# Six chunks of the last row group interleaved with the second group's chunks in a graph layer on eight cores

### Which function is being tuned?

```python
deg = clip(sum(adj, axis=1, keepdims=True) + 1.0, 1.0, None)     # adj: 8192 x 8192 of 0 and 1, float32
h_neigh = (adj @ X + X) / deg                                    # X: 8192 x 64, float32
z = concatenate([X, h_neigh], axis=1) @ W + b                    # W: 128 x 64
out = relu(z)
out = out / maximum(norm(out, axis=1, keepdims=True), 1e-12)
result = layernorm(X + out, axis=-1)
```

### What does the change do?

The last group's 64 steps come in 17 chunks instead of 18 (only the last 4 steps are still cut in two). Six of its chunks, 24 steps, are placed behind chunks 4, 6, 8, 10, 12 and 14 of the second group, in the order of the transfers and of TensorE; the other 40 steps follow the second group. The second group's `neighbour_part` comes behind the second of these (8 steps; before, 4), its `degrees` behind the fifth (20 steps, as before). `start_last`, which opens the last group's accumulation, moves from chunk 23 to chunk 19, and `SUMS_TO` counts the chunks that VectorE adds.

```diff
--- before.py
+++ after.py
@@ -17,7 +17,9 @@
 
 
 GROUPS = (4, 3, 1)
-STEPS = ((4,) * 16, (4,) * 16, (2, 2) + (4,) * 14 + (2, 2))
+STEPS = ((4,) * 16, (4,) * 16, (4,) * 15 + (2, 2))
+
+EARLY_AFTER = (4, 6, 8, 10, 12, 14)
 LAST = len(GROUPS) - 1
 BASE = [sum(GROUPS[:g]) for g in range(len(GROUPS))]
 X_PARTS = 8
@@ -32,10 +34,10 @@
 TRANSPOSE_OWN_AT, SELF_PART_AT = 2, 3
 TURN_AT = (4, 5, 7, 9, 11, 12, 14, 16)
 PRODUCT_AT = (5, 6, 8, 10, 12, 13, 15, 17)
-START_LAST_AT = 23
-
-NEIGHBOURS_AT = (None, 2, 1)
-DEGREES_AT = (None, 2, 5)
+START_LAST_AT = 19
+
+NEIGHBOURS_AT = (None, 2, len(EARLY_AFTER) + 1)
+DEGREES_AT = (None, 2, len(EARLY_AFTER) + 4)
 ENDING_AT = 4
 assert sum(GROUPS) == OWN and all(sum(s) == NB for s in STEPS) and max(GROUPS) * P <= BANK
 assert GROUPS[LAST] == 1 and PART * D <= BANK and OWN <= PART
@@ -57,19 +59,31 @@
         self.landing = 16 * (index // SLOTS + 1)
 
 
+def plan_order():
+    order, early = [], 0
+    for g in range(LAST):
+        for number in range(len(STEPS[g])):
+            order.append((g, number))
+            if g == LAST - 1 and number in EARLY_AFTER:
+                order.append((LAST, early))
+                early += 1
+    return order + [(LAST, number) for number in range(early, len(STEPS[LAST]))]
+
+
 def plan_chunks():
     chunks, at = [], 0
-    for g, steps in enumerate(STEPS):
-        for number, s in enumerate(steps):
-            chunks.append(Chunk(len(chunks), g, number, sum(steps[:number]), s, at))
-            at += chunks[-1].width
+    for g, number in plan_order():
+        chunks.append(Chunk(len(chunks), g, number, sum(STEPS[g][:number]), STEPS[g][number], at))
+        at += chunks[-1].width
     return chunks
 
 
 CHUNKS = plan_chunks()
 SLOT_WIDTH = max(c.width for c in CHUNKS)
 GROUP_END = [1 + max(c.index for c in CHUNKS if c.group == g) for g in range(len(GROUPS))]
-SUMMED = GROUP_END[LAST - 1]
+
+
+SUMS_TO = [sum(c.group < LAST for c in CHUNKS[:i + 1]) for i in range(len(CHUNKS))]
 
 
 HIDDEN_STEPS = ("DEG", "Z", "EPS_DEG", "M", "Y", "EPS_M", "STATS", "MOMENTS", "INV_STD", "SHIFT")
@@ -189,7 +203,7 @@
                 if c.index >= SLOTS:
 
                     sp.wait_ge(chunk_multiplied, c.index - SLOTS + 1)
-                    sp.wait_ge(chunk_summed, min(c.index - SLOTS + 1, SUMMED))
+                    sp.wait_ge(chunk_summed, SUMS_TO[c.index - SLOTS])
                 src = adj[c.at * P:(c.at + c.width) * P].rearrange("(p n) -> p n", p=P)
                 sp.dma_start(ring[:, c.slot, 0:c.width], src).then_inc(chunk_landed[c.slot], 16)
 
@@ -297,7 +311,7 @@
                     nc.vector.tensor_tensor(to, src[:, 0:half], src[:, half:c.width], ALU.add).then_inc(chunk_summed, 1)
                 else:
 
-                    dve.wait_ge(chunk_summed, c.index)
+                    dve.wait_ge(chunk_summed, SUMS_TO[c.index] - 1)
                     nc.vector.tensor_tensor(part[:, :], part[:, :], src, ALU.add).then_inc(chunk_summed, 1)
 
             def fold_sums(g):
@@ -306,7 +320,7 @@
                     width = (SUM_STEPS >> f + 1) * GROUPS[g] * P
                     if f == 0:
 
-                        dve.wait_ge(chunk_summed, GROUP_END[g])
+                        dve.wait_ge(chunk_summed, SUMS_TO[GROUP_END[g] - 1])
                     else:
 
                         dve.wait_ge(sums_folded, g * FOLDS + f)
@@ -410,7 +424,9 @@
             ending = (take_degree, linear, take_norm, residual, take_stats, take_moments, invert_std, normalise)
             nc.vector.memset(xT[D:D + 1, :, :], 1.0).then_inc(ones_set, 1)
 
-            for c in CHUNKS[0:SUMMED]:
+            for c in CHUNKS:
+                if c.group == LAST:
+                    continue
                 add_chunk(c)
                 if c.number + 1 == len(STEPS[c.group]):
                     fold_sums(c.group)
```

### What did one profiled run look like?

The page is one execution under the profiler, slowest core; times in us unless marked ns, Lnnn a source line. Parts: engine busy times, 40 slices in busy tenths (PEclk is TensorE's granted clock), DMA queues, the critical chain, the costliest instruction groups (busy, mean ns, idle before and its releaser), DMA issues.

```text
span 123.2 us, 2048 instructions; the slowest of 8 cores (119.2 to 123.2 us)
## 1 busy us (share of the span) xinstructions
PE 89.2 (72%) x744; PEld 51.9 (42%) x744; DVE 73.1 (59%) x90; ACT 21.4 (17%) x58; POOL 1.0 (1%) x9
## 2 busy tenths in 40 slices
PE   0000078899999999999999999978645599394810
PEld 0000022486464544456454558633112248394810
DVE  2000033777777777777789668989956695144052
ACT  0001400031203122220312330400204000044100
POOL 3000000000000000000000000000000000000000
PEclk9999999999999999999999999999999999959586
DMA  2998999999999999999999999999999999981200
GB/s 74 285 258 252 332 330 335 330 354 338 359 330 338 338 364 327 340 346 367 340 340 341 342 331 360 327 323 365 295 317 329 298 341 340 326 274 41 75 5 13
DMA packets 7786, 36.11 MB, mean 293 GB/s; under 512 B 992, under 2 KB 1760, under 8 KB 5600
## 3 DMA queue, kind: packets, MB, share of 16 engines
q1 hardware_dynamic: 7632, 35.92, 86.9%
q10 hardware_dynamic: 144, 0.07, 0.4%
HBM read 35.72 MB, written 0.26 MB: 292 GB/s over the span
## 4 chain that ended last, share of the span: by engine, by line
DMA 67%; PE 10%; DVE 8%; issue 6%; SPq 5%; ACT 1%; DVEq 0%; ACTq 0%
DMA ring<-adj 67%; PE last_ps L442 8%; SPq L194 5%; DVE sums L301 4%; PE hT_ps L431 1%; DVE sums L297 1%; DVE sums L313 1%; PE zn_ps L513 0%; PE deg_ps L527 0%; ACT hT L247 0%; SPq L187 0%; DVE out_sb L402 0%; ACT std L259 0%; DVE z L340 0%; DVE y L374 0%
## 5 line engine op out<-in xcount | busy, mean ns | idle before, releaser
L431 PE MATMUL hT_ps<-ring,x_sb 128*64 128x512 f32 (+1 forms) x256 | 55.6, 560 | 24.0 <-DMA ring<-adj 24.0
L301 DVE TENSOR_TENSOR sums<-sums,ring 128x2048 f32<-128x2048 f32 (+1 forms) x28 | 56.7, 2024 | 17.7 <-DMA ring<-adj 17.5
L431 PEld LDWEIGHTS hT_ps<-ring,x_sb 128*64 128x64 f32 x256 | 18.6, 138 | 47.3 <-issue 41.0
L297 DVE TENSOR_TENSOR sums<-ring 128x1024 f32<-128x1024 f32 (+1 forms) x4 | 4.3, 1089 | 15.3 <-DMA ring<-adj 15.3
L442 PE MATMUL last_ps<-xw,ring 128*64 128x65 f32 x256 | 11.3, 265 | 2.0 <-issue 2.0
L442 PEld LDWEIGHTS last_ps<-xw,ring 128*64 128x64 f32 x256 | 11.0, 179 | 2.4 <-issue 2.1
L460 PEld LDWEIGHTS last_ps<-identity,x_sb 128*128 128x128 f32 x64 | 7.7, 191 | 6.3 <-issue 6.3
L476 PEld LDWEIGHTS z_self_ps<-w_neigh_pair,x_pairs 128*128 128x128 f32 x64 | 7.8, 191 | 4.7 <-issue 4.7
L460 PE MATMUL last_ps<-identity,x_sb 128*128 128x128 f32 x64 | 9.3, 288 | 0.0
L476 PE MATMUL z_self_ps<-w_neigh_pair,x_pairs 128*128 128x128 f32 x64 | 9.1, 285 | 0.0
L241 ACT ACTIVATE xw<-z_self_ps 128x512 f32<-128x512 f32 x8 | 4.8, 599 | 19.0 <-PE z_self_ps L476 19.0
(11 more groups left out here) (43 smaller groups left out, 32.2 us busy)
## 6 DMA issues: line engine op xcount, KB each, us to landing
ring<-adj SPq DMA_DIRECT2D x16, 1024.0 KB, 32.0
ring<-adj SPq DMA_DIRECT2D x16, 768.0 KB, 28.1
ring<-adj SPq DMA_DIRECT2D x14, 256.0 KB, 11.9
x_sb<-x SPq DMA_DIRECT2D x1, 2048.0 KB, 10.5
ring<-adj SPq DMA_DIRECT2D x4, 128.0 KB, 15.4
out<-out_sb SPq DMA_DIRECT2D x1, 224.0 KB, 4.2
params_sb<-params ACTq DMA_DIRECT2D x1, 64.0 KB, 10.7
out<-out_sb SPq DMA_DIRECT2D x1, 32.0 KB, 1.5
```

The lines of the kernel that those rows point to most:

```text
L297: nc.vector.tensor_tensor(to, src[:, 0:half], src[:, half:c.width], ALU.add).then_inc(chunk_summed, 1)
L301: nc.vector.tensor_tensor(part[:, :], part[:, :], src, ALU.add).then_inc(chunk_summed, 1)
L431: last = nc.tensor.matmul(hT_ps[g][half * D:(half + 1) * D, 0:c.cols], x_sb[:, j, :], ring[:, c.slot, s * c.cols:(s + 1) * c.cols], start= ...
```

### How fast was the old version?

| | us |
|---|---|
| median of 3 runs (lowest to highest) | 124.35 (123.24 to 125.13) |
| the profiled execution: time / span of its slowest core (5) | 124.79 / 123.2 |
| spans of the 8 cores | 119.2 to 123.2 |
| busy TensorE / VectorE / ScalarE (share of the span) | 89.2 (72%) / 73.1 (59%) / 21.4 (17%) |
| chain that ended last: transfers of adj / TensorE / VectorE | 67% / 10% / 8% |
| HBM read, mean rate over the span | 35.72 MB, 292 GB/s (some 340 GB/s from 20 to 80 us) |
| store of 224 KB / of 32 KB, issue to landing | 4.2 / 1.5 |

### What did the forecast say?

The adjacency stream bounds the kernel until about 110.8 us, then late TensorE sets the end. Moving 24 of 64 steps out of its tail gains 0.6 to 3.3 us: 124.35 - 2.0 = 122.3 us, range 120.2 to 124.3.

### What happened to the run time?

The kernel now needs 1.2% more time.

| | before | after |
|---|---|---|
| median of 13 runs (lowest to highest), us | 124.58 (123.24 to 126.11) | 125.79 (124.84 to 126.77) |
| ratio to the kernel before, 95% interval | | 1.0121 (1.0078 to 1.0164) |
| span of the slowest core in the profiled execution, us | 123.2 (core 5) | 124.2 (core 3) |

A forecast was written before the change was run, and what follows sets the result against it.

The forecast's parts named there:

- TensorE's lateness: On TensorE after the stream's end: it works off the last group until 117.63 us, 6.8 us late, and sets the end.
- two pauses: On TensorE in the last group's tail: stops of 2.12 and 1.99 us that no wait explains, slow records behind each.
- the sum: At the kernel's end: it comes forward by 0.6 to 3.3 us, taken as 2.0, so 124.35 - 2.0 = 122.3 us.
- the path that the prediction held to be done in time: Second group's ending, ahead of the last group's on VectorE: 7.3 us from degrees to store, VectorE free at 114 to 116.6 us.
- a gain of 0.6 to 3.3 us: At the kernel's end: how far it was to come forward; 2.0 us was taken.
- Its last products: Second group on TensorE: last chunk lands 4.6 us later, so products start near 104.5 instead of 99.89 us.
- The degrees: Second group's degrees: expected at 108 to 110.5 us, where they stood at 107.28 us before.
- The slower rival: Both pauses ahead of second group's degrees, store from 119.3 us taking 4.2 us: 125.5 us; slower by over 2% 0.06.
- the first pause hides: TensorE's pause next to the second group's end may hide behind the stream; then TensorE ends near 114 to 115 us.
- The stream's end: Adjacency transfers: the last chunk lands at about 110.8 us, unchanged, since the change moves no bytes.
- the place in the program that the prediction gave them: TensorE's pauses, tied to program, not data: first next to the second group's end, second before the last 55 records.

### Why was the prediction wrong?

- **The main cause.** The change slows the kernel by 1.2% (ratio 1.0121) because the second group's ending has become the path to the end. This ending is the chain of small steps on VectorE and ScalarE that turns the group's products into output; from its first step, the degree, to its last on VectorE, the shift, it takes about 6 us. With six chunks of the last group ahead of it in the stream, the second group's last products start 6.2 us later in the two profiled executions (medians of the eight cores, 99.4 to 105.6), its degree 3.8 us later (a pause of 1.5 to 2.4 us that stood ahead of it on TensorE is gone) and its shift at 116.7 instead of 112.8 us. VectorE takes the last group's first step only behind that shift, so this step moved from 114.7 to 116.9 us, though TensorE had finished the last group at 114.9. Leaving this ending out took 2.1% from the changed kernel (ratio 1.0121 to 0.9906; by the medians of all runs 125.79 to 124.75 us) and nothing from the kernel before (1.0053, interval 0.9993 to 1.0112). In the kernel before without this ending the last group's first step, which there waits for TensorE alone, stood at 115.8 us in the median; against that the 116.9 us of the changed kernel are 1.1 us more, close to the 1.2 us of the measured times.

- **The step that failed.** The forecast was 122.3 us (120.2 to 124.3); the kernel took 125.79. The prediction took TensorE's lateness as the thing that sets the end, 6.8 us behind the stream, and read it off the slowest core of one execution, where TensorE finished at 117.63 us behind two pauses and with records at a lower clock. On the other seven cores of that execution it finished between 113.6 and 115.4 us. So on these there were some 3 us less to win than the sum assumed, and TensorE's end did not move: its median is 114.6 us before and 114.9 after. What set the end instead was the path that the prediction held to be done in time, VectorE with the second group's ending: it was put at 114 to 116.6 us and came at 115.6 to 118.4. Even the prediction's own 114 to 116.6 us, set against 114.6 instead of 117.63, forecasts no change to 2 us slower and not a gain of 0.6 to 3.3 us. (117.63 less its 114 would also be 3.6 and not 3.3.)

- **The second group started from a point that was read too early.** Its last products were put near 104.5 us, 4.6 us (24 steps of 64 KB at 340 GB/s) behind the 99.89 us of that one core; the cores show 105.0 to 106.7, in the median 105.6. The degrees were put at 108 to 110.5 us; VectorE had them at 109.7 to 112.5. The 4.6 us themselves hold up better than the 6.2 us of the profiled pair suggest. In two other profiled executions in which the second group's chunks stand in the stream as before, one of the kernel before without the second group's ending and one of the changed kernel with nothing interleaved, these products start at 101.2 and 101.1 us in the median. With six chunks ahead they start at 105.6, 105.9 and 106.0 us in three executions, 4.4 to 4.9 us later. So the profiled execution of before was some 1.7 us early at this point; why it was is not shown.

- **The slower rival was near in number, not in mechanism.** The prediction's slower outcome, 125.5 us, had both pauses ahead of the second group's degrees, these at 112 us, and the store of 224 KB, started at 119.3 us and 4.2 us long, landing last. (119.3 + 4.2 is 123.5; with the 1.6 us between span and time of the execution before that gives 125.1, not 125.5.) On the slowest core the degrees did come at 112.5 us and the store at 119.8. But no pause stood ahead of the degrees, and the store landed 2.0 us after its issue, before the last group's store was issued at 122.4 us. That the time came out near 125.5 us is in part luck.

- **What held.** TensorE's end was put at 114 to 115 us if the first pause hides, and came at 114.9 in the median (113.3 to 116.9). The stream's end stayed about where it was (DMA share 0.76 after, 0.70 before, from 108 to 112 us on the slowest cores). The mechanism of the loss was named too: VectorE goes through the second group's ending before the last group's. The trace shows it plainly, with the last group's step at 118.48 us, 0.11 us behind the start of the shift and 3.3 us after TensorE was done. The Trainium skill (PSUM — Partial Sum Buffer, section "Engine vs sequencer instructions") states that the queues of VectorE and ScalarE are strictly first in, first out; that row agrees. The pauses on TensorE fit the place in the program that the prediction gave them: before, the first stood ahead of the second group's last three degree records on all eight cores, and after the change it is gone from there; the second stayed ahead of the last 55 records, on six cores.

- **Where the degrees stand on TensorE is worth most of the loss.** In the changed kernel they stand behind the fifth remaining chunk of the last group, so they wait for chunks to land (the fourth and fifth are multiplied from 110.77 us on, on the slowest core) when the sums are folded already (108.25 + 1.62 = 109.87 us). Moved two chunks forward, with nothing else changed, the kernel took 124.80 us, 1.0 us less, and its ratio to the kernel before was 0.9982 (0.9941 to 1.0023). The earlier degrees start the chain that sets the end earlier, by 0.6 us in the median; the last group's products come no sooner for it, TensorE ended at 116.0 us instead of 114.9. So the last group's first step came forward on the slowest core (118.48 to 117.39 us) and not in the median (116.9 in both).

- **The loss is no price per interleaved chunk.** With three chunks interleaved instead of six the kernel took 123.35 us in four runs, ratio 0.9857 (0.9769 to 0.9944): the second group's shift (113.5 to 115.7 us) and TensorE's end (113.6 to 116.1) then come together. The end is the later of two paths; six chunks ahead push one of them past the other. Why three come out faster than none is not shown.

- **What stays open.** With no chunk interleaved but the rest of the change kept, the kernel took 125.44 us, ratio 1.0046 (0.9992 to 1.0101). That interval leaves out 1.012 as the price of the other cut of the last group and the earlier opening of its accumulation, yet not a small one: a pause of 3.2 to 4.2 us before the last degree records delayed the second group there as well, and TensorE's end, not the second group's shift, released the last group's first step on all eight cores.

### What carries over to other kernels?

Work moved ahead in a shared stream delays everything behind it: before moving it, follow the delayed part to its own end, with its chain of small steps and the place of that chain in the queues it shares with the last part. Size the gain on all cores and on more than one execution: the slowest core of one can hold an accident (here 117.63 us against 113.6 to 115.4) that the change will not give back, and a whole execution can run early (here by some 1.7 us). When two paths end near each other, try moving less: here three chunks ahead gave a ratio of 0.9857 and six 1.0121.

### What did the hardware show unexpectedly?

TensorE pauses that no wait explains stand at fixed places of its program. In the kernel before, one comes before the last three records of the second group's degrees (1.5 to 2.4 us on all eight cores), another before the last 55 records of the last group (0.4 us on one core, 0.8 to 2.0 us on seven). In the changed kernel the first is gone and the second is left on six cores (0.3 to 2.6 us). Between the two, the kernel before has 124 matmul records on TensorE and as many weight loads. The profile also lists two DMA queues of the kind "instruction", with 6 and 4 packets (0.10 and 0.03 MB); whether the pauses are waits for these was not tried, and what causes them is not shown.

What follows such a pause varies. On core 5 of before, the granted clock was 0.50, the lower level of 1.2 GHz, from 108 to 110 us, after the pause of 2.12 us that ended at 106.89; on core 6 it stayed at 1.00, the level of 2.4 GHz, after a pause of 1.58 us. The last 55 records took 3.30 us on core 5, behind a pause of 1.99 us, and 1.85 us on core 7, behind one of 2.03 us; the length of the pause does not decide it.
